# Selective-scan stage on one core: the sum over states as accumulating transposes, tokens on partitions for the gate, B's rows in five slots

## The chip, the cores and the metric

The kernel runs on one core of one Trainium2 chip. The metric is the device time of one execution in microseconds; lower is better. Engines are TensorE (PE; its weight loads are listed apart as PEld), VectorE (DVE), ScalarE (ACT), GpSimd (POOL) and SyncE (SP), which issues most DMAs. Each engine works through its own instructions in order and waits on semaphores for the others.

## The reference

The input is x, 16 sequences of 512 tokens of 128 features. A mixture-of-experts layer, a two-layer Mamba block and a second mixture-of-experts layer follow one another. The change lies in the Mamba block, which for each layer does this, all in fp32 (d_inner 256, 16 states, convolution over 4 tokens, dt rank 8):

```python
h  = layernorm(x)
xc, z = split(h @ in_w.T)                      # 2 x 256
xc = silu(causal_conv4(xc) + cb)
dt, B, C = split(xc @ xp_w.T, [8, 24])         # 8, 16, 16
dt = softplus(dt @ dtp_w.T + dtp_b)
for t in range(512):                           # per sequence
    s = exp(dt[t] * A) * s + dt[t] * xc[t] * B[t]     # s is [256, 16]
    y[t] = sum_n s[:, n] * C[t, n]
y  = (y + xc * Dp) * silu(z)
x  = y @ out_w.T + x
```

## The kernel before

`emit_attention` works through 32 units (2 layers x 16 sequences, `NU`). A unit's 256 inner features lie on the partitions in two halves (`EH` = 2) with the 512 tokens along the free dimension. `body(u, par, layer)` exists once per engine and runs over the 16 states n (`NST`); after each state, `step` calls `pieces` for the units u, u+1 and u+2. A piece belongs to unit v and has a position p: n-16 when v = u+2, n when v = u+1, n+16 when v = u. The constants `..._AT` set the position of every piece on its engine, and so the order written out by hand: while unit u is being scanned, units u+1 and u+2 go through normalisation, transposition, convolution, silu, the projections and softplus, and unit u-1 is gated and projected out.

Per state, 13 of the 16 (`NORM`) go this way: ScalarE makes dA = exp(dt A) (L1329, a ring of 8); VectorE multiplies DTX = dt*xc in PSUM by B's row, broadcast to all partitions, into DBX (L1403), and scans both halves into a slot of `H` (L1409, a ring of 8). For n = 4, 8, 13 (`BY_POOL`) GpSimd makes the product with B ahead of time into `DS` (L1472), ScalarE writes the powers into DBX (L1288), and VectorE only scans (L1417). GpSimd multiplies the scanned state by C's row in place (L1491), and TensorE adds it to `Y` in PSUM by a matmul with the identity (L1591), after the D term has started Y (L1587). When all 16 states are in, VectorE gates: yb = Y * silu(z) (`gate`, L1378, at n = 3 of the next unit), which frees Y. TensorE then projects y out and adds the residual in PSUM (`project_out`, L1549 and L1554), and ScalarE copies it to `r_tail` (L1243).

The two PSUM banks `HB` are shared in turn by the transposed x (L1511), the convolution (L1519), z (L1526), the projection to dt, B and C (`project_dbl`, L1534, copied to `dblT` at L1249 and stored to `bc_dram`), the output and the dt projection (L1545). Softplus is made by ScalarE in parts (L1260 to L1275; u at L1271), finished by GpSimd (`lost_part`, L1455 and L1457) and summed by VectorE (`sum_dt`, L1370). GpSimd multiplies dt by xc (`make_dtx`, L1464) and ScalarE copies that to DTX (`copy_dtx`, L1281), which frees and refills what every product of the next unit reads.

SP loads B's and C's rows, 256 KB each by a broadcast over the partitions. B has four slots (`RB`); the load into a slot waits (`dbu`) for the product that last read it. Since 13 rows share 4 slots, row 0 of a unit follows row 12 of the unit before:

```python
def held_by(m, ring):
    return NN + m - ring if m >= ring else m + ring * (per_unit(m, ring) - 1)
...
sp.wait_ge(dbu, EH * (NN * u + held_by(m, RB) + 1))
sp.dma_start(Bb[:, s, :], bc_dram[par, n].partition_broadcast(P)).then_inc(B_loaded[s], 16)
```

## Time and profile before

| what | value |
|---|---|
| median of 3 runs | 3174.15 us (3170.36 to 3180.48) |
| the profiled execution, its own time | 3179.22 us |
| its span, first to last instruction | 3177.5 us |
| mean granted TensorE clock over the span | 0.880 of 2.4 GHz |
| the 32 units of the Mamba block, first to last gate | 761.5 to 2528.4 us |

The profile is one execution. Busy times are sums over an engine's instructions; idle time before an instruction is put down to what released it. TensorE's instructions are pipelined, and their ends are modelled: a group's time holds the last one's end, which overlaps what follows. An fp32 matmul is recorded as two instructions. PEclk, the granted clock, is a share of 2.4 GHz: 0.50 is 1.2 GHz, 1.00 is 2.4 GHz.

### The profile page before, as it was taken

The numbers are of one execution on the slowest core, as the hardware profiler recorded it, in microseconds if no ns is written. First come the engines' busy times: TensorE is split into PE (matmuls) and PEld (weight loads), VectorE is DVE, ScalarE is ACT, GpSimd is POOL, SyncE is SP. The second block draws the span as 40 slices with busy tenths as digits, with TensorE's granted clock in tenths as the row PEclk, the third lists the DMA queues.
The fourth block names the chain that finished last, engine by engine and source line by source line (L and its number), as shares of the span: only waits on it lengthen the run. The fifth ranks groups of instructions, "written<-read, shape, count | busy, mean of one in ns | idle before, by whom it ended". The sixth has DMA issues, their size and how long they took to land. (4 is left out here: it accounts for less than half of the span.)

```text
span 3177.5 us, 35887 instructions
## 1 busy us (share of the span) xinstructions
PE 2281.9 (72%) x8112; PEld 1232.9 (39%) x8112; DVE 2219.4 (70%) x3852; ACT 1600.4 (50%) x2391; POOL 2415.4 (76%) x1525
## 2 busy tenths in 40 slices
PE   2218999058888888788887888888878622279990
PEld 2116777013333333333333333333333211157770
DVE  6432221639999999999999999999999776412224
ACT  2213332266666667666666776666667243223330
POOL 3664666339999999999999999999989657746661
PEclk9999999569989999899999999999999855589995
DMA  9614443724554545555455455554544441034435
GB/s 299 210 32 120 104 115 88 207 84 149 175 158 157 166 153 171 156 149 176 154 164 164 152 173 155 157 169 150 167 158 154 138 123 60 22 84 112 111 94 165
DMA packets 402289, 452.53 MB, mean 142 GB/s; under 512 B 47588, under 2 KB 253088, under 8 KB 399968
## 3 DMA queue, kind: packets, MB, share of 16 engines
q1 hardware_dynamic: 361632, 420.75, 44.0%
q0 software_dynamic: 30720, 24.63, 2.9%
q10 hardware_dynamic: 9856, 6.29, 0.6%
q8 instruction: 24, 0.39, 0.1%
q14 instruction: 57, 0.47, 0.0%
HBM read 375.18 MB, written 88.83 MB: 146 GB/s over the span
## 5 line engine op out<-in xcount | busy, mean ns | idle before, releaser
L1491 POOL TENSOR_TENSOR Hst<-Hst,Cb 128x1024 f32<-128x1024 f32 x512 | 1197.8, 2360 | 115.3 <-DVE Hst L1409 114.6
L1591 PE MATMUL Y_a<-Hst,ident 128*128 128x512 f32 x2048 | 977.2, 620 | 61.2 <-POOL Hst L1491 60.9
L1409 DVE TENSOR_TENSOR_SCAN Hst<-dA,DBX 128x512 f32<-128x512 f32 x832 | 964.6, 1200 | 0.0
L1591 PEld LDWEIGHTS Y_a<-Hst,ident 128*128 128x128 f32 x2048 | 391.9, 199 | 605.8 <-issue 445.0
L1403 DVE TENSOR_TENSOR DBX<-DTX,Bb 128x512 f32<-128x512 f32 x832 | 529.4, 682 | 95.3 <-DMA Bb<-bc_rows 89.7
L790 POOL DMA_INDIRECT y_rows<-ye,rows_out x320 | 393.3, 1229 | 259.1 <-DVE ye L764 178.8
L1329 ACT ACTIVATE dA<-dt,lt 128x511 f32<-128x511 f32 x832 | 532.9, 709 | 35.7 <-DVE dt L1370 21.0
L735 ACT ACTIVATE hT<-H,b 128x615 f32<-128x615 f32 x256 | 198.0, 774 | 385.7 <-PE H L715 381.5
L572 POOL DMA_INDIRECT xe_slots<-xn,sidx x256 | 257.9, 1008 | 150.1 <-issue 82.1
L700 PE MATMUL Y<-w,hT 128*128 128x128 f32 (+1 forms) x2560 | 318.0, 276 | 2.1 <-DVE ye L764 2.1
L715 PE MATMUL H<-xeT,w 128*128 128x512 f32 (+1 forms) x1024 | 309.5, 436 | 8.4 <-ACT hT L735 6.4
L751 DVE COPY xeT<-XT 128x615 f32<-128x615 f32 x64 | 51.1, 798 | 370.0 <-PE XT L687 370.0
L700 PEld LDWEIGHTS Y<-w,hT 128*128 128x128 f32 (+1 forms) x2560 | 297.3, 187 | 2.5 <-issue 2.5
L1288 ACT ACTIVATE DBX<-dt,lt 128x512 f32<-128x512 f32 x192 | 132.0, 689 | 300.9 <-DVE Hst L1409 300.4
L1587 PE MATMUL Y_a<-xc,lt 128*128 128x512 f32 x128 | 116.9, 1067 | 207.5 <-DVE yb L1378 207.5
L1519 PE MATMUL HB_a<-hT_a,pk 128*128 128x512 f32 x512 | 229.0, 600 | 3.0 <-ACT hT_a L1222 3.0
L1472 POOL TENSOR_TENSOR DS<-dtx,Bs 128x1024 f32<-128x1024 f32 x96 | 226.6, 2360 | 0.3 <-POOL dtx L1464 0.3
L715 PEld LDWEIGHTS H<-xeT,w 128*128 128x128 f32 x1024 | 172.1, 194 | 134.4 <-issue 125.0
L1417 DVE TENSOR_TENSOR_SCAN Hst<-DBX,DS 128x512 f32<-128x512 f32 x192 | 222.9, 1201 | 0.0
L761 DVE TENSOR_TENSOR ye<-Y,b 128x512 f32<-128x512 f32 x64 | 44.3, 692 | 188.8 <-PE Y L700 188.8
L1519 PEld LDWEIGHTS HB_a<-hT_a,pk 128*128 128x128 f32 x512 | 98.2, 192 | 128.0 <-issue 124.2
L1587 PEld LDWEIGHTS Y_a<-xc,lt 128*128 128x128 f32 x128 | 37.2, 320 | 266.1 <-DVE yb L1378 140.3
(150 smaller groups left out, 2402.3 us busy)
## 6 DMA issues: line engine op xcount, KB each, us to landing
Cb<-bc_rows SPq DMA_DIRECT2D x512, 256.0 KB, 3.4
Bb<-bc_rows SPq DMA_DIRECT2D x416, 256.0 KB, 3.6
w<-in_w SPq DMA_DIRECT2D x128, 256.0 KB, 3.7
Bs<-bc_rows SPq DMA_DIRECT2D x96, 256.0 KB, 4.8
xe_slots<-empty SPq DMA_DIRECT2D x10, 1983.4 KB, 23.5
xe<-xe_slots SPq DMA_DIRECT2D x64, 258.0 KB
yk<-y_rows SPq DMA_DIRECT2D x32, 512.0 KB, 6.1
y_rows<-zeros SPq DMA_DIRECT2D x8, 1024.0 KB, 12.5
```

The source lines that it names most:

```text
L572: nc.gpsimd.indirect_dma_start(out=xe_dram, in_=xn[:, par, k, t, :], in_offset=None, out_offset=bass.IndirectOffsetOnAxis(ap=sidx[:, par, ...
L700: ins = nc.tensor.matmul(Y[0:n, s * D:(s + 1) * D], hT[:, par, k, at:at + n], w2[:, par, k, :], start=(k == 0), stop=(k == KF - 1))
L715: ins = nc.tensor.matmul(H[:, k % 2, a:b], w1[:, par, k * P:(k + 1) * P], xeT[:, par, a:b], start=True, stop=True)
L790: nc.gpsimd.indirect_dma_start(out=y_rows, in_=ye[0:n, q, s, :], in_offset=None, out_offset=bass.IndirectOffsetOnAxis(ap=rows_out[0:n, q, ...
L1329: ins = nc.scalar.activation(dA[:, m % RA, h, 1:], dt[:, par, h, 1:], ACT.Exp, scale=late[:, layer, a:a + 1])
L1403: v_.tensor_tensor(DBX[:, h, :], DTX[:, h, :], Bb[:, s, :], ALU.mult).then_inc(dbu, 1)
L1409: v_.tensor_tensor_scan(H[:, n % RH, h, :], dA[:, m % RA, h, :], DBX[:, h, :], 0.0, ALU.mult, ALU.add).then_inc(scanned, 1)
L1417: v_.tensor_tensor_scan(H[:, n % RH, h, :], DBX[:, h, :], DS[:, i, h, :], 0.0, ALU.mult, ALU.add).then_inc(scanned, 1)
L1472: g_.tensor_tensor(DS[:, i], dtx[:], Bs[:, i, :].unsqueeze(1).to_broadcast([P, EH, L]), ALU.mult).then_inc(ds_made, 1)
L1491: g_.tensor_tensor(H[:, n % RH], H[:, n % RH], Cb[:, s, :].unsqueeze(1).to_broadcast([P, EH, L]), ALU.mult).then_inc(h_times_c, 1)
L1519: ins = mm(HB[:, 1 - h, :], W[:, w, o:o + P], hT[:, i:i + L], start=(i == 0), stop=(i == DC - 1))
L1591: ins = mm(Y[:, h, :], ident[:], H[:, n % RH, h, :], start=False, stop=(n == NST - 1))
```

## The change

The sum over the states is no longer a matmul with the identity of the whole state, but eight transposes of 128 x 128 per state (4 token tiles x 2 halves) that add up in `Y`, which so has tokens on the partitions ([P, CT, DI]). The D term and z are computed in that layout (operands exchanged), `zs` and `yb` have it too. After the gate, `transpose_y` turns yb back by eight transposes into HB, ScalarE copies it to `ybT` (`evict_ybT`), and `project_out` reads that; the gate of the next unit waits for the transposes instead of the output projection. B's rows have five slots, the fifth for row 12 alone; SP loads them three states ahead (`B_AHEAD`), the first rows of a unit and GpSimd's three rows while the unit before is running. Several pieces change places: the transposition of x from position -5 to -8, the convolution from -4 to -6, the output projection from 1 to 2, the projections to dt, B, C from 0 to 2 and of dt from 2 to 3, silu of x from 8 to 6, the steps from the residual to the logarithm from 10 and 13 to 11 and 12, and GpSimd's products and ScalarE's powers for n = 4, 8, 13. Declarations of semaphores are left out of the diff.

```diff
@@ -1011,12 +1011,13 @@
     STATS_AT, AGGR_AT, GATE_AT, SUM_AT = -9, -8, 3, 12
     SCALARS_AT, LOST_AT, DTX_AT = -9, 9, 12
-    NORM_AT, HT_AT, SILU_X_AT, SILU_Z_AT, RESIDUAL_AT, DBL_AT, PARTS_AT, EXP_AT, LN_AT, DTX_COPY_AT = -2, 1, 8, 10, 13, 10, 13, 13, 13, 18
-    XT_AT, CONV0_AT, CONV1_AT, Z0_AT, Z1_AT, PROJECT_AT, XPROJ_AT, DTPROJ_AT = -5, -4, -4, -3, -1, 1, 0, 2
+    NORM_AT, HT_AT, SILU_X_AT, SILU_Z_AT, RESIDUAL_AT, DBL_AT, PARTS_AT, EXP_AT, LN_AT, DTX_COPY_AT = -2, 1, 6, 10, 11, 11, 11, 11, 12, 18
+    XT_AT, CONV0_AT, CONV1_AT, Z0_AT, Z1_AT, PROJECT_AT, XPROJ_AT, DTPROJ_AT = -8, -6, -6, -3, -1, 2, 2, 3
+    YT_AT, YT_COPY_AT = 1, 10
     BY_POOL = (4, 8, 13)
-    PRODUCT_AT = {15: 4, 21: 8, 18: 13}
-    POWERS_AT = {26: 4, 29: 8, 31: 13}
-    RB, RC, RA, RH = 4, 4, 8, 8
+    PRODUCT_AT = {14: 4, 21: 8, 15: 13}
+    POWERS_AT = {26: 4, 27: 8, 30: 13}
+    RB, RC, RA, RH, B_AHEAD = 4, 4, 8, 8, 3
     NORM = [n for n in range(NST) if n not in BY_POOL]
     NN, NP = len(NORM), len(BY_POOL)
     PRODUCT_ORDER = [sum(q < p for q in PRODUCT_AT) for n in BY_POOL for p in PRODUCT_AT if PRODUCT_AT[p] == n]
@@ -1029,6 +1030,14 @@
     def held_by(m, ring):
         return NN + m - ring if m >= ring else m + ring * (per_unit(m, ring) - 1)
+    WHOLE = NN - NN % RB
+    B_SLOT = [m % RB if m < WHOLE else RB + m - WHOLE for m in range(NN)]
+    B_TURN = [B_SLOT[:m].count(B_SLOT[m]) for m in range(NN)]
+    B_TURNS = [B_SLOT.count(B_SLOT[m]) for m in range(NN)]
+    B_HELD = [max(k for k in range(NN + m) if B_SLOT[k % NN] == B_SLOT[m]) for m in range(NN)]
+    NB = RB + NN % RB
     top = ExitStack()
     with top:
@@ -1049,7 +1058,7 @@
         xn = sb("xn_a", [P, CT, D])
         hT = sb("hT_a", [P, DC - 1 + L])
         xc = sb("xc", [P, 2, EH, L])
-        zs = sb("zs", [P, 2, EH, L])
+        zs = sb("zs", [P, 2, CT, DI])
         dt = sb("dt", [P, 2, EH, L])
         dtx = sb("dtx", [P, EH, L])
         rel = sb("rel", [P, EH, L])
@@ -1061,15 +1070,16 @@
         ln_one = sb("ln_one", [P, 1])
         neg_ln_one = sb("neg_ln_one", [P, 1])
         dblT = sb("dblT", [NX, L])
-        yb = sb("yb", [P, EH, L])
+        yb = sb("yb", [P, CT, DI])
+        ybT = sb("ybT", [P, EH, L])
         dA = sb("dA", [P, RA, EH, L])
         H = sb("Hst", [P, RH, EH, L])
-        Bb = sb("Bb", [P, RB, L])
+        Bb = sb("Bb", [P, NB, L])
         Cb = sb("Cb", [P, RC, L])
         if NP:
             Bs = sb("Bs", [P, NP, L])
             DS = sb("DS", [P, NP, EH, L])
-        Y = top.enter_context(nc.psum_tensor("Y_a", [P, EH, L], F32))
+        Y = top.enter_context(nc.psum_tensor("Y_a", [P, CT, DI], F32))
         HB = top.enter_context(nc.psum_tensor("HB_a", [P, EH, L], F32))
         DTX = top.enter_context(nc.psum_tensor("DTX", [P, EH, L], F32))
         DBX = top.enter_context(nc.psum_tensor("DBX", [P, EH, L], F32))
@@ -1174,18 +1186,28 @@
                     own_wait(sp, spare_s, r_ready, v + 1)
                     sp.dma_start(r_units[v + NSEQ], r_tail[:]).then_inc(r_stored, 16)
+                def load_for_pool(v, q):
+                    own_wait(sp, spare_s, bc_stored, 16 * v + 16)
+                    if NP:
+                        own_wait(sp, spare_s, ds_made, NP * v)
+                    for i, n in enumerate(BY_POOL):
+                        sp.dma_start(Bs[:, i, :], bc_dram[q, n].partition_broadcast(P)).then_inc(Bs_loaded[i], 16)
+                def load_b(v, q, m):
+                    s = B_SLOT[m]
+                    sp.wait_ge(dbu, EH * (NN * v + B_HELD[m] + 1))
+                    sp.dma_start(Bb[:, s, :], bc_dram[q, NORM[m]].partition_broadcast(P)).then_inc(B_loaded[s], 16)
                 def body(u, par, layer):
-                    own_wait(sp, spare_s, bc_stored, 16 * u + 16)
-                    for i, n in enumerate(BY_POOL):
-                        own_wait(sp, spare_s, ds_made, NP * u)
-                        sp.dma_start(Bs[:, i, :], bc_dram[par, n].partition_broadcast(P)).then_inc(Bs_loaded[i], 16)
                     for n in range(NST):
-                        if n in NORM:
-                            m = NORM.index(n)
-                            s = m % RB
-                            sp.wait_ge(dbu, EH * (NN * u + held_by(m, RB) + 1))
-                            sp.dma_start(Bb[:, s, :], bc_dram[par, n].partition_broadcast(P)
-                                         ).then_inc(B_loaded[s], 16)
+                        if n + B_AHEAD < NST:
+                            if n + B_AHEAD in NORM:
+                                load_b(u, par, NORM.index(n + B_AHEAD))
+                        elif exists(u + 1):
+                            if n + B_AHEAD == NST:
+                                load_for_pool(u + 1, 1 - par)
+                            if n + B_AHEAD - NST in NORM:
+                                load_b(u + 1, 1 - par, NORM.index(n + B_AHEAD - NST))
                         s = n % RC
                         sp.wait_ge(h_times_c, NST * u + n + 1)
                         sp.dma_start(Cb[:, s, :], bc_dram[par, NST + n].partition_broadcast(P)
@@ -1201,6 +1223,10 @@
                 sp.sem_inc(r_stored, 16 * NSEQ)
                 load_head_residual(0)
                 load_head_residual(1)
+                load_for_pool(0, 0)
+                for n in range(B_AHEAD):
+                    if n in NORM:
+                        load_b(0, 0, NORM.index(n))
                 units(sp.Fori, body)
                 store_residual(NU - 1)
                 sp.wait_ge(r_stored, 16 * (NSEQ + NU))
@@ -1235,7 +1261,14 @@
                         act.wait_ge(z_made, EH * v + h + 1)
                         if h == 0 and over(v, 2):
                             act.wait_ge(yb_ready, v - 1)
-                        nc.scalar.activation(zs[:, q, h, :], HB[:, 1 - h, :], ACT.Silu).then_inc(z_ready, 1)
+                        nc.scalar.activation(zs[:, q, 2 * h:2 * h + 2].rearrange("p t e -> p (t e)"), HB[:, 1 - h, :],
+                                             ACT.Silu).then_inc(z_ready, 1)
+                def evict_ybT(v):
+                    for h in range(EH):
+                        act.wait_ge(ybT_made, EH * v + h + 1)
+                        nc.scalar.copy(ybT[:, h, :], HB[:, h, :]).then_inc(ybT_ready, 1)
                 def evict_residual(v):
@@ -1301,6 +1334,8 @@
                         if p == SILU_Z_AT:
                             silu_z(v, q)
                             act.preload_act_table_set(EXP_LN)
+                    if p == YT_COPY_AT and over(v, 2):
+                        evict_ybT(v - 2)
                     if p == RESIDUAL_AT and over(v, 2):
                         evict_residual(v - 2)
                     if exists(v):
@@ -1340,6 +1375,7 @@
                 nc.scalar.activation(neg_ln_one[:], ln_one[:], ACT.Identity, scale=-1.0).then_inc(ln_one_ready, 1)
                 start(pieces)
                 units(act.Fori, body)
+                evict_ybT(NU - 1)
                 evict_residual(NU - 1)
             @block.vector
@@ -1372,7 +1408,7 @@
                 def gate(v, q):
-                    own_wait(dve, spare_d, out_ready, v)
+                    own_wait(dve, spare_d, ybT_made, EH * v)
                     own_wait(dve, spare_d, z_ready, EH * v + EH)
                     dve.wait_ge(reduced, RH + NST * v + NST)
                     v_.tensor_tensor(yb[:], Y[:], zs[:, q], ALU.mult).then_inc(yb_ready, 1)
@@ -1393,9 +1429,9 @@
                         done = EH * (NST + NST * u + n)
                         if n in NORM:
                             m = NORM.index(n)
-                            s = m % RB
+                            s = B_SLOT[m]
                             made = EH * (NN + NN * u + m)
-                            dve.wait_ge(B_loaded[s], 16 * (per_unit(s, RB) * u + m // RB) + 16)
+                            dve.wait_ge(B_loaded[s], 16 * (B_TURNS[m] * u + B_TURN[m]) + 16)
                             for h in range(EH):
                                 if n == 0 and h == 0:
                                     own_wait(dve, spare_d, dtx_ready, u + 1)
@@ -1522,13 +1558,18 @@
                 def project_z(v, w, h):
                     pe.wait_ge(x_ready, EH * v + h + 1)
-                    o = OZ + h * P
-                    mm(HB[:, 1 - h, :], W[:, w, o:o + P], hT[:, DC - 1:], start=True, stop=True).then_inc(z_made, 1)
+                    for t in range(2):
+                        o = DC - 1 + (2 * h + t) * P
+                        ins = mm(HB[:, 1 - h, t * DI:(t + 1) * DI], hT[:, o:o + P], W[:, w, OZ:OZ + DI],
+                                 start=True, stop=True)
+                    ins.then_inc(z_made, 1)
                 def project_dbl(v, q, w):
                     pe.wait_ge(x_ready, EH * v + EH)
                     pe.wait_ge(z_ready, EH * v + 1)
+                    if over(v, 2):
+                        pe.wait_ge(ybT_ready, EH * (v - 1))
                     for h in range(EH):
                         o = OXP + h * NX
                         ins = mm(HB[0:NX, 1, :], W[:, w, o:o + NX], xc[:, q, h, :], start=(h == 0), stop=(h == EH - 1))
@@ -1544,14 +1585,22 @@
                         o = ODT + h * P
                         mm(HB[:, h, :], W[0:RK, w, o:o + P], dblT[0:RK, :], start=True, stop=True).then_inc(pre_made, 1)
+                def transpose_y(v):
+                    pe.wait_ge(yb_ready, v + 1)
+                    for h in range(EH):
+                        for t in range(CT):
+                            ins = nc.tensor.transpose(HB[:, h, t * P:(t + 1) * P], yb[:, t, h * P:(h + 1) * P], ident[:])
+                        ins.then_inc(ybT_made, 1)
                 def project_out(v, w):
+                    pe.wait_ge(ybT_ready, EH * v + EH)
                     pe.wait_ge(rt_loaded, 16 * v + 16)
                     mm(HB[:, 0, :], ident[:], r_tail[:].rearrange("p t d -> p (t d)"), start=True, stop=False)
-                    pe.wait_ge(yb_ready, v + 1)
                     for t in range(CT):
                         for h in range(EH):
                             o = OOW + h * D
-                            ins = mm(HB[:, 0, t * D:(t + 1) * D], yb[:, h, t * P:(t + 1) * P],
+                            ins = mm(HB[:, 0, t * D:(t + 1) * D], ybT[:, h, t * P:(t + 1) * P],
                                      late[:, w, o:o + D], start=False, stop=(t == CT - 1 and h == EH - 1))
                     ins.then_inc(out_ready, 1)
@@ -1567,11 +1616,13 @@
                             project_z(v, w, 0)
                         if p == Z1_AT:
                             project_z(v, w, 1)
-                    if p == PROJECT_AT and over(v, 2):
+                    if p == YT_AT and over(v, 2):
                         if exists(v):
                             pe.wait_ge(z_ready, EH * v + EH)
                         else:
                             pe.wait_ge(dt_ready, v)
+                        transpose_y(v - 2)
+                    if p == PROJECT_AT and over(v, 2):
                         project_out(v - 2, layer_of(v - 2, w))
                     if exists(v):
                         if p == XPROJ_AT:
@@ -1582,13 +1633,18 @@
                 def body(u, par, layer):
                     pe.wait_ge(yb_ready, u)
                     pe.wait_ge(x_ready, EH * u + EH)
-                    for h in range(EH):
-                        o = ODG + h * P
-                        mm(Y[:, h, :], late[:, layer, o:o + P], xc[:, par, h, :], start=True, stop=False)
+                    for t in range(CT):
+                        for h in range(EH):
+                            o = ODG + h * P
+                            mm(Y[:, t, h * P:(h + 1) * P], xc[:, par, h, t * P:(t + 1) * P], late[:, layer, o:o + P],
+                               start=(t % 2 == 0 and h == 0), stop=False)
                     for n in range(NST):
                         pe.wait_ge(h_times_c, RC + NST * u + n + 1)
-                        for h in range(EH):
-                            ins = mm(Y[:, h, :], ident[:], H[:, n % RH, h, :], start=False, stop=(n == NST - 1))
+                        for t in range(CT):
+                            for h in range(EH):
+                                ins = mm(Y[:, t, h * P:(h + 1) * P], H[:, n % RH, h, t * P:(t + 1) * P], ident[:],
+                                         is_transpose=True, start=False,
+                                         stop=(n == NST - 1 and t % 2 == 1 and h == EH - 1))
                         ins.then_inc(reduced, 1)
                         step(u, par, n, layer, pieces)
@@ -1597,6 +1653,7 @@
                 start(pieces)
                 units(pe.Fori, body)
                 pe.wait_ge(r_ready, NU - 1)
+                transpose_y(NU - 1)
                 project_out(NU - 1, NL - 1)
```

## Rows read from the trace of the kernel before

**Rows 1.** Busy time by stretch: PE, PEld, DVE, ACT, POOL; clock, DMA, GB/s.
```profile
1000.00:1500.00 500.00, 429.46 (x1043) 183.87 (x1042) 473.50 (x592) 341.75 (x494) 460.81 (x229) 0.92 0.52 162
1500.00:2000.00 500.00, 424.61 (x1025) 180.84 (x1023) 477.35 (x598) 336.59 (x485) 459.11 (x227) 0.93 0.51 159
```

**Rows 2.** The gate's line L1378: ns min/median/max, first and last start.
```profile
L1378 DVE TENSOR_TENSOR yb<-Y_a,zs x32: 1196/1197/1225, 761.5 to 2528.4; 128x1024 f32<-128x1024 f32 x32
```

**Rows 3.** Idle us before L1403, whole span; a wait, 800 to 2400.
```profile
  DMA Bb<-bc_rows: 89.7, 33
...
PE Y_a L1587 <- DVE yb L1378: 185.3, 28, 7.7
```

**Rows 4.** Timeline at a unit's end: start, us, line; idle before.
```profile
1547.09 1.26 DVE L1403 TENSOR_TENSOR DBX<-DTX,Bb 128x512 f32<-128x512 f32 x2
1548.27 2.31 DVE L1409 TENSOR_TENSOR_SCAN Hst<-dA,DBX 128x512 f32<-128x512 f32 x2
1548.38 0.32 SPq L1187 DMA_DIRECT2D Bb<-bc_rows  x1
1552.41 1.30 DVE L1403 TENSOR_TENSOR DBX<-DTX,Bb 128x512 f32<-128x512 f32 x2 [1.83 <-DMA Bb<-bc_rows]
...
1566.10 1.20 DVE L1378 TENSOR_TENSOR yb<-Y_a,zs 128x1024 f32<-128x1024 f32 x1
```

**Rows 5.** Costliest groups by line, whole span: count, busy us, mean ns, idle.
```profile
L1491 POOL TENSOR_TENSOR Hst<-Hst,Cb 128x1024 f32<-128x1024 f32 x512 | 1197.8, 2360 | 115.3 <-DVE Hst L1409 114.6
L1409 DVE TENSOR_TENSOR_SCAN Hst<-dA,DBX 128x512 f32<-128x512 f32 x832 | 964.6, 1200 | 0.0
L1403 DVE TENSOR_TENSOR DBX<-DTX,Bb 128x512 f32<-128x512 f32 x832 | 529.4, 682 | 95.3 <-DMA Bb<-bc_rows 89.7
```

**Rows 6.** Timeline of TensorE: D term, output projection, transposes, a state, convolution.
```profile
1510.95 3.78 PE L1587 MATMUL Y_a<-xc,lt 128*128 128x512 f32 x4 [6.51 <-DVE yb L1378]
...
1521.45 1.95 PE L1554 MATMUL HB_a<-lt,yb 128*128 128x128 f32 x16
...
1544.92 0.60 PE L1511 MATMUL HB_a<-ident,xn_a 128*128 128x128 f32 x4
1545.42 1.99 PE L1591 MATMUL Y_a<-Hst,ident 128*128 128x512 f32 x4
1547.24 7.03 PE L1519 MATMUL HB_a<-hT_a,pk 128*128 128x512 f32 x16
...
2739.95 1.97 PE L358 MATMUL PT<-ident,xg 128*128 128x128 f32 x8 [3.71 <-ACT xg L310]
```

**Rows 7.** Timeline of ScalarE and GpSimd, softplus of the next unit.
```profile
1518.88 0.58 ACT L1249 COPY dblT<-HB_a 40x512 f32<-40x512 f32 x1 [4.22 <-PE HB_a L1534]
...
1530.98 1.15 ACT L1271 ACTIVATE u<-w1p,minus_one 128x1024 f32<-128x1024 f32 x1
...
1533.62 2.37 POOL L1455 TENSOR_TENSOR u<-ux,u 128x1024 f32<-128x1024 f32 x1
```

**Rows 8.** Timeline of ScalarE and GpSimd, normalisation to the copy of DTX.
```profile
1534.21 1.63 ACT L1215 ACTIVATE xn_a<-r_head,h_nmr,h_rstd 128x128 f32<-128x128 f32 x4
...
1540.36 0.69 ACT L1288 ACTIVATE DBX<-dt,lt 128x512 f32<-128x512 f32 x1 [0.42 <-DVE Hst L1409]
1541.54 2.56 ACT L1329 ACTIVATE dA<-dt,lt 128x511 f32<-128x511 f32 x4 [0.48 <-DVE dt L1370]
1545.56 0.78 ACT L1222 ACTIVATE hT_a<-HB_a,pk 128x512 f32<-128x512 f32 x1 [1.47 <-PE HB_a L1511]
...
1547.64 7.02 POOL L1491 TENSOR_TENSOR Hst<-Hst,Cb 128x1024 f32<-128x1024 f32 x3
...
1548.44 1.02 ACT L1281 COPY DTX<-dtx 128x1024 f32<-128x1024 f32 x1 [0.88 <-DVE DBX L1403]
```

**Rows 9.** Busy time by stretch, columns as in group 1.
```profile
1514.00:1516.00 2.00, 2.00 (x4) 0.70 (x4) 2.00 (x3) 0.65 (x1) 1.78 (x1) 0.57 0.37 127
...
2740.00:2752.00 12.00, 5.54 (x24) 5.00 (x24) 4.76 (x12) 1.01 (x1) 9.26 (x10) 0.50 0.08 23
```

More of the change, by code:

```diff
@@ L1079, in emit_attention @@
         r_stored = sem("r_stored")
-        B_loaded = [sem(f"B_loaded{i}") for i in range(RB)]
+        B_loaded = [sem(f"B_loaded{i}") for i in range(NB)]
         C_loaded = [sem(f"C_loaded{i}") for i in range(RC)]
@@ L1115, in emit_attention @@
         yb_ready = sem("yb_ready")
+        ybT_made = sem("ybT_made")
+        ybT_ready = sem("ybT_ready")
         out_ready = sem("out_ready")
```

## The prediction

> **What bounds the kernel now.** I first read the busy time by stretch. In two stretches of 500 us in the middle of the state-space stage VectorE is busy 473.50 and 477.35 us, GpSimd 460.81 and 459.11, TensorE 429.46 and 424.61, ScalarE about 340 [rows 1]. So VectorE sets the pace, GpSimd is 3% behind it, and what TensorE saves is worth nothing by itself. The gates (one per unit of 512 tokens, 32 of them) start at 761.5 and 2528.4 us [rows 2]: 1766.9/31 = 57.0 us per unit. VectorE is busy 54.0 to 54.4 us of that, GpSimd 52.3 to 52.5.
>
> Then I asked what VectorE waits for. Before L1403, the product with B's row, it sat idle 89.7 us in 33 waits, all for the DMA of B [rows 3]: once per unit, 2.8 us. That is all but a few tenths of its idle time. The timeline shows why [rows 4]. The row for n=0 goes into the slot that the product of n=15 (the row at 1547.09) has to release, so SP issues the DMA at 1548.38, when the last scan is already running; that scan ends at 1550.58, the row arrives for a product at 1552.41. The other line to look at is TensorE: it waits 185.3 us in 28 units for the gate, 6.6 us each, before it may start on the next Y [rows 3]. That is slack, and the change spends it.
>
> The scans (964.6 us over 832), products (529.4 over 832) and GpSimd's 512 multiplications by C at 2360 ns [rows 5] aren't touched.
>
> **The change part by part.**
> *B's rows.* With a fifth slot, m=12 (n=15) no longer shares with m=0. Row 0 of the next unit now goes where row 10 lay and is issued at step 13 of the unit before, some ten microseconds ahead of its use, against the 4.0 us from issue to product in rows 4. Gain: between 0 (something else is late in the same place) and 89.7 us; I take 89.7. SP now holds, ahead of each C load, the B load for three states later. It waits for a product that VectorE makes three or four states after the previous user of that slot began, while the C load behind it already waits for GpSimd to finish the state four back; so a C row is held up by little, and GpSimd uses it several states later. The three rows for GpSimd move to the end of the previous unit, where their users (steps 14 and 15) come right after them in program order; the dt/B/C projection that they need is stored half a unit before.
>
> *Sum over the states.* Each state was 4 instructions of 512 columns, 1.99 us with the last one's end; it becomes 8 transposes of 128. Four at full clock took 0.60 us, so 8 take at most 1.2; eight at half clock took 1.97 [rows 6, 9]. TensorE thus does a state for 0.8 us less, and at the low clock for the same. Per unit that is up to 13 us of TensorE, off the path: gain 0. The D term and z have the same columns as before with the operands exchanged. For 128-wide fp32 pieces the near row is the output projection, 16 instructions in 1.95 us, against 3.78 us for the D term's four at half clock [rows 6]: no more than 2 us either way, at a place with slack. The gate is the same 1024 elements per partition.
>
> *Turning y back.* 8 more transposes (1.2 to 2.0 us) and two ScalarE copies. I price a copy at 0.58, the copy of dblT [rows 7], and at most 0.78, that of hT [rows 8]. Per unit 1.2 to 1.6 us on an engine that is busy under 70%. It is paid for in the open only once, after the last gate: +2.4 us (1.2 + 2 x 0.58), up to 3.6.
>
> *The moved steps* decide whether something else is late.
> (a) ScalarE now does the powers of state 8 at step 11, and behind them residual, dblT copy, softplus. The powers wait for scan 7 as before, so only the dblT copy (0.58) and its hand-over, about 1 us together, are new between them and u. u was done at 1532.13; GpSimd came for it at 1533.62 [rows 7]. A slack of 1.5 us becomes about 0.5: no cost. Half clock in the small projection there would add about 1 us, and GpSimd has 54.2 - 52.4 = 1.8 us a unit to spare.
> (b) The powers of state 13 come at step 14, and the normalisation (1.63 us) and one more pair dA (1.28) now stand between them and the DTX copy. From 1541.05 [rows 8]: +1.63 +1.28 (state 15) +2.56 (states 0 and 1) +0.78 (hT) +1.28 = 1548.6, then the copy's 1.02 = 1549.6. The last scan ends at 1550.58 [rows 4]. Slack 1.0 us, where ScalarE used to wait 0.88 us for the product of n=15. Cost 0; I allow 0.1 us a unit for jitter, 3 us in all, and 1 us a unit (31 us) as the bad end.
> (c) TensorE's transpose of the next x moves to step 8, but waits for the normalisation, now at 1542.7, about 2 us before its old 1544.92 [rows 6, 8]. TensorE idles ahead of it, having reduced state 8. hT follows at about 1547.4. Convolution: 7.03 us at full clock [rows 6]. In this trace, after the idle 6.51 us before the D term, the granted clock was 0.50 and came back only in the stretch 1514 to 1516 (mean 0.57) [rows 6, 9], some 4.8 us after TensorE's restart at 1510.95. So I add 2.4 us: the convolution ends at 1556.8. Five states (at 1.0, between 0.9 and 1.2) and half of z (0.9) bring the last sum to 1562.7. GpSimd's own last product comes at about 1547.64 + 2 x 2.34 + 2.36 (the product now made at step 14) + 2.34 = 1557.0 [rows 8], which doesn't bind. The gate, with the idle 1.83 us taken out, is due at 1566.10 - 1.83 = 1564.27. Slack 1.6 us, narrow but positive: cost 0.
> (d) GpSimd's three products with B move between steps; their number stays. With a unit of 54.2 us it is 97% busy and runs a few states behind; eight slots of H and the deadlines in (c) allow that.
>
> *Sum*, against the profiled execution's own 3179.2 us: -89.7 +2.4 +3 = 3095. The three timed runs have their median 5 us lower, at 3174.15, so 3090 in their terms, 2.7% less.
>
> **The clock, weighed.** Rows show that a long dense stretch gets full clock and an idle of 5 to 7 us loses it [rows 6, 9]; none shows what a run of transposes does. The Trainium skill, "TensorE: Matmul & The Clock Gate", Part 4 (PE-mode transpose), says that transposes don't bring the full clock because they don't count as TensorE being busy. This trace neither shows nor refutes it: its transposes come in fours and eights. By that rule more of (c) runs at half clock, which is the second rival.
>
> **The rivals.**
> 1. *Part of the gain is given back* on ScalarE or GpSimd: (a) or (b) is late by 0.7 to 2.5 us a unit. For it: slacks of 0.5 and 1.0 us, GpSimd at 97%. Against: every wait there is at present for VectorE. 31 units times that is 22 to 78 us: 3110 to 3165.
> 2. *Slower: the gate is late because TensorE stays at half clock from the normalisation on.* The chain in (c) at half clock: 1547.4 + 14.1 + 5 x 1.97 + 1.8 = 1573.2, 8.9 us past the due 1564.27. The unit would be 54.2 + 8.9 = 63.1 us, 6.1 more than now: +189 us, 3363. It decides from a lateness of 2.8 us (the removed wait), so from 2.8 + 1.6 + 2.4 = 6.8 us of half-clock loss, half of the whole chain. For it: TensorE's work thins out and its largest part becomes transposes. Against: the convolution is 16 dense matmuls and the clock came back under less. I take 3180 to 3363, with the smaller values likelier.
> 3. *The change doesn't do what it says*: row 0 of B still arrives late, because SP is held at one of the loads ahead of it, or the DTX copy ends just where the row used to arrive. Then the unit stays 57 us and the time is 3165 to 3184. Against: the rows ahead are all freed by VectorE several states earlier.
>
> **How the numbers follow.** Forecast 0.60 (its own range 3075 to 3110: 89.7 fully won and the runs' scatter of 5 us below, half of (b)'s bad end above); rival 1 0.15; no change 0.08; slower 0.17. About 0.3% (10 us) is what this kernel's timing can tell from no change. Faster: 0.60 + 0.15 = 0.75. To leave out no more than 2 in 10 the range goes from 3074 through rival 1 and most of the unchanged case: 3074 to 3180.
>
> **What would show it.** VectorE: no idle before the product of n=0, gates 54 to 54.5 us apart; 97% or more busy. TensorE: eight transposes per state in 1.0 to 1.2 us at full clock, 2.0 at half; its wait for the gate shrinks from 6.6 to about 2 us. GpSimd: 97%, little wait for scans. I am wrong if VectorE's gate shows idle time that ends with the last transposes (rival 2), if idle before L1403's successor ends with the DTX copy, or before dt's sum with GpSimd's rel (rival 1), or with the DMA of B (rival 3).

## The result, and the profile after

The changed kernel takes 3089.76 us (median of 4 runs, 3085.42 to 3090.81) against 3174.86 us for the kernel before (here also the median of 4 runs): ratio 0.9729, 95% interval 0.971 to 0.9747. The prediction was 3090, its range 3074 to 3180. The profiled execution took 3085.42 us with a span of 3083.7 us, 93.8 us less than the one before.

Busy time by stretch, kernel after (PE, PEld, DVE, ACT, POOL, then clock, DMA share, GB/s), beside [rows 1]:

```profile
1000.00:1500.00 500.00, 343.42 (x1879) 261.98 (x1880) 500.00 (x623) 366.43 (x538) 485.16 (x239) 0.84 0.60 171
1500.00:2000.00 500.00, 361.21 (x1905) 279.53 (x1904) 500.00 (x625) 367.10 (x537) 484.89 (x239) 0.83 0.57 170
```

In these stretches VectorE has no idle time at all, GpSimd is 97% busy, TensorE fell from 86% to about 70%, and its mean granted clock from 0.92 and 0.93 to 0.84 and 0.83. The gate's line, and the idle time before the product with B (L1403 is now L1439), beside [rows 2, 3]:

```profile
L1414 DVE TENSOR_TENSOR yb<-Y_a,zs x32: 1187/1206/1225, 752.3 to 2428.7; 128x1024 f32<-128x1024 f32 x32
...
  ACT DTX L1314: 5.5, 1
```

The units are (2428.7 - 752.3)/31 = 54.08 us long instead of 57.0, and the 33 waits for B's DMA are gone; the 5.5 us are those of the very first product, which were there before. At a unit's end the timeline shows how much room there is, beside [rows 4, 8]:

```profile
1538.39 0.43 SPq L1199 DMA_DIRECT2D Bb<-bc_rows  x1
...
1552.27 1.28 DVE L1439 TENSOR_TENSOR DBX<-DTX,Bb 128x512 f32<-128x512 f32 x2
1553.45 2.33 DVE L1445 TENSOR_TENSOR_SCAN Hst<-dA,DBX 128x512 f32<-128x512 f32 x2
1555.69 1.28 DVE L1439 TENSOR_TENSOR DBX<-DTX,Bb 128x512 f32<-128x512 f32 x2
...
1553.64 1.02 ACT L1314 COPY DTX<-dtx 128x1024 f32<-128x1024 f32 x1 [0.25 <-DVE DBX L1439]
```

Row 0 of B is issued 17 us before its product. The DTX copy ends at 1554.66, 1.0 us before that product and 1.1 us before the end of the scan ahead of it (1555.78), and ScalarE even waited 0.25 us to begin it. TensorE, beside [rows 6]: first the pieces on either side of the gate, then, in the next unit, those from the last sum ahead of its idle time to the convolution.

```profile
1509.96 1.03 PE L1563 MATMUL HB_a<-pk,hT_a 128*128 128x256 f32 x4
1516.16 3.78 PE L1639 MATMUL Y_a<-lt,xc 128*128 128x128 f32 x16 [5.17 <-DVE yb L1414]
...
1536.60 1.09 PE L1645 MATMUL Y_a<-ident,Hst 128*128 128x128 f32 x8 [0.61 <-POOL Hst L1527]
1547.97 1.09 PE L1547 MATMUL HB_a<-ident,xn_a 128*128 128x128 f32 x4 [10.28 <-ACT xn_a L1241]
1548.85 3.41 PE L1645 MATMUL Y_a<-ident,Hst 128*128 128x128 f32 x16
1552.22 7.14 PE L1555 MATMUL HB_a<-hT_a,pk 128*128 128x512 f32 x16
```

The stretches around them, columns as in the first fence:

```profile
1540.00:1542.00 2.00, 0.00 (x0) 0.00 (x0) 2.00 (x2) 0.85 (x2) 1.92 (x2) 0.92 0.87 153
1547.00:1552.00 5.00, 4.03 (x20) 4.06 (x20) 5.00 (x6) 5.00 (x10) 5.00 (x3) 0.51 0.75 210
1552.00:1554.00 2.00, 2.00 (x7) 0.89 (x6) 2.00 (x4) 1.75 (x4) 2.00 (x2) 1.00 0.80 220
```

A state's eight transposes take 1.09 us (0.9 us when several states follow one another) where a state took 1.99. TensorE goes idle for 10.28 us, and the clock falls to 0.50 near 1541.7. It then runs nothing but transposes, 20 of them, and the clock is back at 1.00 when the convolution starts at 1552.22. The half of z behind the sum of n=15 starts at 1509.96; the gate starts at 1514.88, so the slack there is 4.9 us. TensorE's own wait for the gate (us, times, longest; 800 to 2300 us) is now 4.9 us a unit:

```profile
PE Y_a L1639 <- DVE yb L1414: 137.7, 28, 5.3
```

### The profile page after: what moved, and what is told of

It is laid out like the page before. It is cut to its first block and busy times, and to the rows that moved or that the text cites. A ratio compares the mean times of both kernels' runs of the same rounds, so it can differ in the third digit from the quotient of the medians.

```text
span 3083.7 us, 41539 instructions
## 1 busy us (share of the span) xinstructions
PE 1959.2 (64%) x10928; PEld 1519.5 (49%) x10928; DVE 2215.0 (72%) x3852; ACT 1626.1 (53%) x2455; POOL 2412.7 (78%) x1525
## 5 line engine op out<-in xcount | busy, mean ns | idle before, releaser
L1645 PE MATMUL Y_a<-ident,Hst 128*128 128x128 f32 x4096 | 592.8, 308 | 35.6 <-POOL Hst L1527 35.6
L1645 PEld LDWEIGHTS Y_a<-ident,Hst 128*128 128x128 f32 x4096 | 553.9, 162 | 113.6 <-issue 60.3
L1439 DVE TENSOR_TENSOR DBX<-DTX,Bb 128x512 f32<-128x512 f32 x832 | 531.0, 687 | 5.5 <-ACT DTX L1314 5.5
L1547 PE MATMUL HB_a<-ident,xn_a 128*128 128x128 f32 x128 | 35.5, 432 | 401.4 <-ACT xn_a L1241 389.9
L1555 PE MATMUL HB_a<-hT_a,pk 128*128 128x512 f32 x512 | 242.7, 628 | 6.0 <-ACT hT_a L1248 5.9
L1547 PEld LDWEIGHTS HB_a<-ident,xn_a 128*128 128x128 f32 x128 | 22.9, 217 | 409.3 <-ACT xn_a L1241 235.4
L1639 PE MATMUL Y_a<-lt,xc 128*128 128x128 f32 x512 | 116.3, 419 | 153.4 <-DVE yb L1414 153.4
L1639 PEld LDWEIGHTS Y_a<-lt,xc 128*128 128x128 f32 x512 | 108.1, 321 | 165.8 <-DVE yb L1414 102.2
```

Source lines behind the costliest of these rows:

```text
L1439: v_.tensor_tensor(DBX[:, h, :], DTX[:, h, :], Bb[:, s, :], ALU.mult).then_inc(dbu, 1)
L1555: ins = mm(HB[:, 1 - h, :], W[:, w, o:o + P], hT[:, i:i + L], start=(i == 0), stop=(i == DC - 1))
L1639: mm(Y[:, t, h * P:(h + 1) * P], xc[:, par, h, t * P:(t + 1) * P], late[:, layer, o:o + P], start=(t % 2 == 0 and h == 0), stop=False)
L1645: ins = mm(Y[:, t, h * P:(h + 1) * P], H[:, n % RH, h, t * P:(t + 1) * P], ident[:], is_transpose=True, start=False, stop=(n == NST - 1 an ...
```

## The experiments

Times are medians; ratios are to the kernel before on the same chip. Units are the gate's first to last start over 31. The diffs show the lines that matter; `...` stands for lines between them. The tables `B_SLOT` and `B_HELD`, the fifth buffer and VectorE's wait for a row are as in the change where an experiment uses them.

**1. The fifth slot alone, on the kernel before.**

```diff
-        s = m % RB
-        sp.wait_ge(dbu, EH * (NN * u + held_by(m, RB) + 1))
+        s = B_SLOT[m]
+        sp.wait_ge(dbu, EH * (NN * u + B_HELD[m] + 1))
```

> The kernel before with B's fifth slot and nothing else: no transposes, no look-ahead, the old places of all steps. Theory (the wait for row 0 of B is the whole gain): VectorE's idle time before the product of n=0 falls from 2.8 us a unit to under 0.3, TensorE stays over 80% busy, and the time is that of the changed kernel: 3080 to 3105 us. Rival (the thinner TensorE is needed as well, since with a unit of 54 us the old sums make the gate late): half of the gain, 3120 to 3145 us, with VectorE idle before the gate.

3163.68 us, ratio 0.9958 (0.9944 to 0.9972); units of 56.5 us. Neither theory: VectorE's waits (engine, line, releaser, us, times, longest; 800 to 2300 us) still have one entry, B's DMA:

```profile
DVE DBX L1410 <- DMA Bb<-bc_rows: 66.5, 27, 4.1
```

The timeline at a unit's end shows why:

```profile
1532.71 1.30 SPq L1188 DMA_DIRECT2D Bs<-bc_rows  x3
1534.07 0.42 SPq L1194 DMA_DIRECT2D Bb<-bc_rows  x1
...
1540.62 1.30 DVE L1410 TENSOR_TENSOR DBX<-DTX,Bb 128x512 f32<-128x512 f32 x2 [1.40 <-DMA Bb<-bc_rows]
```

Row 0 no longer waits for the product of n=15, but SP issues it behind GpSimd's three rows of 256 KB at the start of the unit, and 6.5 us pass from its issue to its product, against 4.0 in [rows 4].

**2. The fifth slot, and row 0 issued ahead of those three rows.**

```diff
     own_wait(sp, spare_s, bc_stored, 16 * u + 16)
+    sp.wait_ge(dbu, EH * (NN * u + B_HELD[0] + 1))
+    sp.dma_start(Bb[:, 0, :], bc_dram[par, 0].partition_broadcast(P)).then_inc(B_loaded[0], 16)
     for i, n in enumerate(BY_POOL):
```

> The kernel before with the fifth slot and one thing more: row 0 of B is issued ahead of GpSimd's three rows at the start of a unit, not behind them; nothing else is loaded earlier. Theory (what was left with the slots alone was the place behind three loads of 256 KB): row 0 arrives within 4 us of its issue, before the last scan ends, idle under 0.5 us a unit, 3085 to 3105 us. Rival (the issue at the start of a unit is too late whatever stands before it): 2 us a unit stay, 3140 to 3165 us.

3140.24 us, ratio 0.9903 (0.9887 to 0.992), units of 55.8 us: the time is at the lower edge of the rival's range, but neither mechanism is right. The timeline:

```profile
1520.62 0.43 SPq L1187 DMA_DIRECT2D Bb<-bc_rows  x1
1521.15 1.31 SPq L1190 DMA_DIRECT2D Bs<-bc_rows  x3
...
1524.56 1.17 SPq L1196 DMA_DIRECT2D Bb<-bc_rows  x1
...
1527.12 1.28 DVE L1412 TENSOR_TENSOR DBX<-DTX,Bb 128x512 f32<-128x512 f32 x2
...
1531.74 1.30 DVE L1412 TENSOR_TENSOR DBX<-DTX,Bb 128x512 f32<-128x512 f32 x2 [1.11 <-DMA Bb<-bc_rows]
```

The product of n=0 (at 1527.12) came without a wait; the one that waits at 1531.74 is n=1, whose row is now the next of B behind the three loads, 7.2 us from issue to product. The stall moved by one state. It isn't enough that the rows change places at the start of the unit; experiment 4 takes them out of it.

**3. The look-ahead alone: SP's new order on the kernel before, with four slots.**

```diff
-    WHOLE = NN - NN % RB
+    WHOLE = NN
-    NB = RB + NN % RB
+    NB = RB
```

(against experiment 4)

> The kernel before with the look-ahead alone: SP's new order, rows three states ahead, GpSimd's three rows early, but four slots, so that row 0 of B still waits for the product of n=15. Theory (slot and look-ahead remove two different delays): GpSimd's loads no longer stand before row 0, but its issue can't come before that product, 2.2 us ahead of its own use, and a row takes about 4 us: 1.5 to 2.0 us idle a unit before the product of n=0, units near 55.8 us, 3125 to 3148 us. Rival 1 (the look-ahead is all that matters): 3080 to 3095 us. Rival 2 (without the slot it is worth nothing): 3165 us or more.

3214.94 us, ratio 1.013 (1.0113 to 1.0148): inside rival 2's range, but slower than the kernel before, for which none of the three had a reason. The two largest waits of VectorE and the largest of GpSimd (800 to 2300 us):

```profile
DVE Hst L1438 <- POOL DS L1493: 53.9, 26, 3.1
DVE DBX L1424 <- DMA Bb<-bc_rows: 34.4, 20, 1.9
...
POOL Hst L1512 <- DMA Cb<-bc_rows: 135.1, 49, 4.0
```

The timeline of SP and GpSimd at a unit's end:

```profile
1541.28 1.27 SPq L1189 DMA_DIRECT2D Bs<-bc_rows  x3
1556.33 0.32 SPq L1194 DMA_DIRECT2D Bb<-bc_rows  x1
...
1560.63 2.37 POOL L1512 TENSOR_TENSOR Hst<-Hst,Cb 128x1024 f32<-128x1024 f32 x1 [3.59 <-DMA Cb<-bc_rows]
```

The wait for B itself fell to 34.4 us in 20 waits, 1.7 us each where there is one, as the theory had it (1.5 to 2.0 us). But SP stands at row 0 from 1542.6 until the product of n=15 is done, 13.8 us, and C's rows are queued behind it. GpSimd waits for C, so its product for n=8, some 25 us on, is late, and VectorE waits for that; in the unit looked at, GpSimd had no idle time between its last wait for C and that product. My expectation left out what stands behind the waiting load.

**4. Slot and look-ahead together, on the kernel before.** No transposes, every step in its old place.

```diff
+    def load_b(v, q, m):
+        s = B_SLOT[m]
+        sp.wait_ge(dbu, EH * (NN * v + B_HELD[m] + 1))
...
+        if n + B_AHEAD < NST:
+            if n + B_AHEAD in NORM:
+                load_b(u, par, NORM.index(n + B_AHEAD))
+        elif exists(u + 1):
+            if n + B_AHEAD == NST:
+                load_for_pool(u + 1, 1 - par)
+            if n + B_AHEAD - NST in NORM:
+                load_b(u + 1, 1 - par, NORM.index(n + B_AHEAD - NST))
```

> The kernel before with the whole of the change to B: the fifth slot, rows loaded three states ahead, and GpSimd's three rows and the first rows of a unit issued while the unit before runs. No transposes, old places of all steps. The slots alone left 2.5 us of waiting a unit, because row 0 was issued behind GpSimd's three rows at the start of a unit and came 6.5 us after its issue. Theory (slot and look-ahead together are the whole gain): no idle on VectorE before the product of n=0, units of 54.1 us, 3080 to 3098 us, TensorE 88 to 90% busy. Rival (the thinner TensorE is needed too): idle on VectorE at the gate or at the DTX copy instead, 3110 to 3150 us.

3082.10 us, ratio 0.9711 (0.9698 to 0.9725). The theory holds: slot and look-ahead bring the whole gain, with the old sums by matmul. Busy time by stretch, and the gate:

```profile
1000.00:1500.00 500.00, 451.41 (x1087) 192.06 (x1086) 500.00 (x624) 354.95 (x513) 484.82 (x239) 0.94 0.59 171
1500.00:2000.00 500.00, 448.51 (x1085) 191.34 (x1083) 500.00 (x625) 359.32 (x517) 484.21 (x239) 0.95 0.57 170
...
L1399 DVE TENSOR_TENSOR yb<-Y_a,zs x32: 1198/1237/1267, 755.1 to 2431.4; 128x1024 f32<-128x1024 f32 x32
```

VectorE is at 500.00 of 500 with TensorE 90% busy; units of 54.07 us, those of the changed kernel (54.08).

**5. The changed kernel without the fifth slot, each row of B loaded in its own step.** Transposes, token layout and new places stay.

```diff
-    WHOLE = NN - NN % RB
+    WHOLE = NN
-        if n + B_AHEAD < NST:
-            if n + B_AHEAD in NORM:
-                load_b(u, par, NORM.index(n + B_AHEAD))
...
+        if n in NORM:
+            load_b(u, par, NORM.index(n))
```

GpSimd's three rows go back to the same place as well, right ahead of the next unit's row 0 (not among the lines shown).

> The changed kernel without the fifth slot: transposes, token layout and the new places stay, but B has four slots and each row is loaded in its own step. Theory: VectorE again waits some 2.8 us a unit for row 0 of B, and the time is that of the kernel before plus the 2.4 us for turning the last y: 3165 to 3190 us. Rival (the transposes bring part of the gain by themselves): 3110 to 3145 us.

3176.99 us, ratio 1.0008 (0.9999 to 1.0017). As the theory had it: the rest of the change is worth nothing while the wait for B stands. VectorE's only wait (800 to 2300 us):

```profile
DVE DBX L1432 <- DMA Bb<-bc_rows: 72.4, 27, 3.7
```

**6. The convolution made twice, in the changed kernel.**

```diff
-    for i in range(DC):
+    for i in list(range(DC)) + list(range(DC)):
```

> The changed kernel with every convolution made twice over (the second overwrites the first, the result is the same): 16 more TensorE instructions of 0.43 us, 6.9 us, in the chain before the gate. The profile after shows the last sum over the states 4.9 us before the gate. Theory (that slack is real and TensorE's time under it is free): late by 6.9 - 4.9 = 2.0 us a unit, up to 2.5 by way of the later silu and powers on ScalarE; 31 units give +62 to +78 us: 3150 to 3170 us, idle on VectorE at the gate or at the scan of n=4. Rival 1 (TensorE off the path altogether): 3090 us. Rival 2 (TensorE on the path): +214 us, 3304 us.

3175.35 us, ratio 1.0003 (0.9992 to 1.0015): 85.6 us more than the changed kernel. Its gates run from 769.5 to 2516.4 us, units of 56.35, 2.27 us more, inside the expected 2.0 to 2.5; VectorE's waits (800 to 2300 us) are where they were expected:

```profile
DVE yb L1414 <- PE Y_a L1645: 48.4, 26, 2.0
DVE Hst L1445 <- PE Y_a L1645: 6.5, 9, 0.8
```

31 x 2.27 = 70 us. The rest was missed, and the time lies above the expected 3150 to 3170: the first gate is 17.2 us later. At the start of the block nothing covers the first two units' convolutions: TensorE is done with the second 15.0 us later (it goes on at 707.34 against 692.30), and the first gate waits 2.0 us.

**7. Three more ScalarE copies before the DTX copy, in the changed kernel.** They write a tile that nothing reads.

```diff
+    for k in range(3):
+        nc.scalar.copy(spent[:, k, :], W[:, 0, 0:EH * L]).then_inc(spent_done, 1)
     act.wait_ge(dtx_made, v + 1)
```

> The changed kernel with three more ScalarE copies of 1024 elements (3.06 us) just before the copy of DTX, into a tile that nobody reads. The profile after shows 0.25 us of waiting before that copy and 1.1 us between its end and the end of the last scan. Theory (the slack of step (b) is 1.35 us, and what goes beyond it is paid in full): 3.06 - 1.35 = 1.7 us a unit, 31 units +53 us: 3135 to 3150 us, with VectorE idle before the product of n=0 released by the DTX copy. Rival 1 (no slack): +95 us, 3185 us. Rival 2 (other cover behind it): 3090 us.

3139.60 us, ratio 0.9884 (0.9869 to 0.99), 49.8 us more than the changed kernel: 1.6 us a unit where 1.7 was expected. VectorE's waits (800 to 2300 us):

```profile
DVE DBX L1445 <- issue: 23.4, 15, 1.6
DVE DBX L1445 <- ACT DTX L1320: 19.2, 12, 1.6
```

Both lines are the product of n=0; in half of the cases the profile names no releaser, but the size is the same.

**8. The sum for dt taken from VectorE, in the changed kernel.**

```diff
-    nc.scalar.activation(HB[:], w1p[:], ACT.Ln).then_inc(ln_done, 1)
+    nc.scalar.activation(lnw[:], w1p[:], ACT.Ln).then_inc(ln_done, 1)
...
+    for h in range(EH):
+        mm(HB[:, h, :], ident[:], lnw[:, h, :], start=True, stop=False)
+    pe.wait_ge(rel_ready, v + 1)
+    for h in range(EH):
+        mm(HB[:, h, :], ident[:], rel[:, h, :], start=False, stop=True).then_inc(dt_summed, 1)
...
+    ins = nc.scalar.activation(dt[:, q, h, :], HB[:, h, :], ACT.Identity, bias=neg_ln_one[:, 0:1])
```

VectorE's sum goes, and the DTX copy moves from position 18 to 17, one step earlier.

> The changed kernel with the sum that makes dt taken from VectorE: ScalarE writes the logarithm to SBUF, TensorE adds it and rel up in PSUM by matmuls with the identity, ScalarE copies the sum to dt with the constant as bias, and the DTX copy comes one step earlier. VectorE loses 1.2 us of its 54.1 us a unit. Theory (VectorE is now the only bound, GpSimd next at 52.5 us busy and one wait of 0.95 us): the unit falls to 53.4 us, 0.7 us times 31, about -20 us: 3060 to 3078 us, GpSimd 98% busy. Rival 1 (nothing else follows): -37 us, 3053 us. Rival 2 (the longer way to dt makes the DTX copy late): 3090 us or more, with VectorE idle before the product of n=0.

3102.18 us, ratio 0.9773 (0.976 to 0.9787), 12 us more than the changed kernel. VectorE has 1.2 us a unit less to do, some 33 us in the 27.5 units between 800 and 2300 us, but it waits 44 us there, and units take 54.5 us. Its waits (800 to 2300 us):

```profile
DVE DBX L1443 <- issue: 26.5, 5, 5.5
DVE yb L1420 <- PE Y_a L1660: 17.7, 19, 2.0
```

TensorE's convolution in one unit, what ScalarE does ahead of it, and a stretch within it (columns as in the first fence):

```profile
1715.66 1.02 ACT L1328 COPY DTX<-dtx 128x1024 f32<-128x1024 f32 x1 [0.60 <-POOL dtx L1504]
1716.62 0.77 ACT L1250 ACTIVATE hT_a<-HB_a,pk 128x512 f32<-128x512 f32 x1
...
1717.44 8.83 PE L1559 MATMUL HB_a<-hT_a,pk 128*128 128x512 f32 x16 [2.11 <-ACT hT_a L1250]
...
1719.00:1721.00 2.00, 2.00 (x4) 0.86 (x3) 2.00 (x4) 2.00 (x5) 2.00 (x2) 0.50 0.77 166
```

The time is where rival 2 had it, but its wait, for a late DTX copy, isn't there. At the gate VectorE waits for TensorE, which stood idle for hT; then the convolution took 8.83 us where the changed kernel's took 7.14, at a granted clock of 0.50 in part, and the gate waits. What stands ahead of hT is the DTX copy, which this edit moved there, with its wait of 0.60 us for GpSimd; in the changed kernel hT came first. hT starts 6.9 us after the normalisation (1709.75), there 5.2 us (1546.19 to 1551.40), so the moved copy and its wait are the size of the delay; the copy in its old place was not run. The other line is five waits of 5.1 to 5.5 us before the product of n=0, at the end of every second unit from 1776 us on, after the DTX copy was done; the profile names nothing that they wait for. What they are stays open.

**9. The changed kernel and experiment 4 side by side.** Both as they were.

> The changed kernel unedited, beside the next run on one chip, to tell 3089.8 and 3082.1 us apart (both so far from separate calls). Both have units of 54.1 us. Theory: what differs is the end, where the changed kernel still turns the last y (2.4 us) and the few microseconds of its longer start: 3084 to 3092 us, 2 to 8 us above the next run.

> The kernel before with the whole of the change to B, once more. Theory (the transposes are worth nothing, or cost the few microseconds of the last turn of y): 3079 to 3085 us, under the changed kernel by 2 to 8 us. Rival (the difference was that of two chips): equal within 2 us.

3089.28 us (ratio 0.9731, 0.9715 to 0.9747) and 3083.81 us (0.9717, 0.9701 to 0.9733). The medians differ by 5.5 us here and by 7.7 us where they ran apart, the same way, but the intervals overlap. The profiles show one difference of that size. In the changed kernel the last gate starts at 2428.74 and is followed by this on TensorE and ScalarE:

```profile
2430.11 1.94 PE L1593 MATMUL HB_a<-ident,yb 128*128 128x128 f32 x8 [1.41 <-DVE yb L1414]
2432.72 2.07 PE L1599 MATMUL HB_a<-r_tail,ident 128*128 128x512 f32 x2 [0.68 <-ACT ybT L1271]
2434.59 2.61 PE L1603 MATMUL HB_a<-lt,ybT 128*128 128x128 f32 x16
...
2437.24 0.59 ACT L1276 COPY r_tail<-HB_a 128x512 f32<-128x512 f32 x1 [4.57 <-PE HB_a L1603]
```

That is 9.1 us from the gate's start to the end of the residual's copy. In experiment 4 the gate starts at 2431.45 and that copy ends at 2435.40, 3.95 us:

```profile
2434.81 0.59 ACT L1264 COPY r_tail<-HB_a 128x512 f32<-128x512 f32 x1 [16.26 <-PE HB_a L1575]
```

So the version with only the change to B is not slower than the changed kernel; in both comparisons it is a few microseconds faster, which these runs don't set clear of noise.

## Why the prediction was right

**B's rows: right in sum.** -89.7 us was predicted; the stretch between first and last gate shrank from 1766.9 to 1676.4 us, by 90.5, and one more wait of 2.7 us went ahead of the first gate: together 0.1 us a unit more than the waits themselves. Row 0 is issued 17 us ahead of its use where I had said some ten. Experiments 1 to 4 correct the reason that I gave. I tied the wait to the slot that row 0 shares with row 12. There were two delays on top of each other: the slot, and the loads at the start of a unit. Taking away one alone brings little or does harm (-0.4% for the slot, +1.3% for the look-ahead), both together bring -2.9%. The sum came out because the change does both. The look-ahead has two parts, GpSimd's three rows early and each row of B three states early; with five slots they were not run apart, so how much of it each is worth is not shown. That a C row "is held up by little" was also right only with the fifth slot: experiment 3 is what it costs otherwise.

**TensorE's saving: gain 0, right.** Experiments 4 and 5 are the two halves of the change: the gain lies in B's rows, and the transposes, the token layout and the new places together bring nothing that can be measured (1.0008 in experiment 5; a few microseconds the wrong way in 9).

**Turning y back: +2.4 us predicted, +5.1 measured** (9.1 against 3.96 us in the kernel before, from its last gate at 2528.37 to the end of this copy at 2532.33).

```profile
2531.74 0.59 ACT L1243 COPY r_tail<-HB_a 128x512 f32<-128x512 f32 x1 [16.27 <-PE HB_a L1554]
```

I priced the transposes at full clock; they took 1.94 us. And I left out that the residual's matmul, which used to run before the gate, now waits behind the copies of ybT, and that it and the projection ran slower (2.07 and 2.61 us against 1.02 and 2.05).

**The moved steps: no cost, right.** (a) GpSimd didn't wait for u in any unit between 800 and 2300 us. (b) The 3 us for jitter weren't spent. The slack, predicted at 1.0 us, is 1.1 us, or 1.35 with the 0.25 us that ScalarE waits; experiment 7 confirms it: its three copies take 2.93 us and cost 1.6. (c) The gate's slack was predicted at 1.6 us and is 4.9. Two terms were too large: five states at 1.0 us, which take 0.9 or less, and the 2.4 us of half clock within the convolution, which ran in 7.14 us. So TensorE's wait for the gate, which I expected to shrink to about 2 us, shrank to 4.9. Experiment 6 shows that the 4.9 us are real: 6.9 us more give a wait of 2 us at the gate.

**The rule about the clock did not hold here.** I set it against the forecast as the reason of rival 2. TensorE fell to 0.50 in its idle 10.28 us and then ran only transposes before the clock came back at 1552. The Trainium skill, "TensorE: Matmul & The Clock Gate", Part 4 (PE-mode transpose), says that transposes don't engage the full clock. This trace shows that they do here, in fp32 (the Trainium skill's figures in that place are for bf16), and the measurement decides. The unit before shows the same: nothing but transposes from 1493.50 us, and the clock back at 1.00 near 1497.3, before its convolution at 1497.75. The mean clock did fall, from 0.92 to 0.84, but over idle time and the first microseconds behind it, which the slack covers.

**The rest of the difference.** The two profiled executions differ by 93.8 us: 90.5 less between the gates, 9.2 less ahead of the first and 5.9 more behind the last. The terms of the prediction come to 84.3. Of the 9.2 us, 2.7 are the wait for B named above and 5.3 lie before the block's first statistics (647.36 and 642.06 us), in a stage that the change doesn't touch; in the twelve profiles these start anywhere between 638.2 and 649.0 us. The medians differ by only 85.1 us, because the profiled execution of the changed kernel was the fastest of its four and the one before lay 4.4 us above its median. So the profiles miss the predicted sum by 9.5 us (the tail 3.5 one way; the 3 of jitter, the start and the gates 13 the other), and which execution was profiled makes up for most of it. That 3090 was met to the microsecond is luck; that it was met within 10 is not.

## What to carry to other kernels

Where one engine is 95% busy, read what ends its last 5% before anything else: here one wait for a DMA per unit was worth 2.9%, and halving another engine's largest job nothing that could be measured. A late load can have several reasons that hide one another (here its slot and the loads ahead of it), and removing one shows only the next. A look-ahead is paid for by whatever stands behind the waiting load on the same queue: free the slot first, then load early.

## What was not expected of the hardware

A row of B (256 KB) takes 3.5 to 3.7 us from issue to landing in the median (kernels before and after, experiments 1 and 2), but 6.5 us passed from issue to product right behind three others issued within 1.3 us (experiment 1), and 7.2 us with one of C's rows and a residual between as well (experiment 2). TensorE's clock went from 0.50 to 1.00 (near 1552) while it ran nothing but transposes, from 1547.97 on. And in experiment 8 there are five unexplained waits of 5.1 to 5.5 us at the end of every second unit, put down to no instruction of another engine.
